# Experts' first products of k and v, moved from the fourth block of an iteration into the first two blocks of the next

**Profiler page.** How to read it: one execution, slowest core, us unless ns; L and a number is a source line. 1 busy time by engine, 2 the same in 40 slices (tenths; PEclk the granted TensorE clock), 3 DMA queues, 4 the chain that set the end, 5 groups by cost and what they waited for, 6 DMA issues and landing times.

```text
span 603.5 us, 14555 instructions
## 1 busy us (share of the span) xinstructions
PE 561.8 (93%) x6010; PEld 440.4 (73%) x6010; DVE 419.3 (69%) x1043; ACT 259.9 (43%) x513; POOL 241.2 (40%) x278
## 2 busy tenths in 40 slices
PE   6579989999999999999899999999999999999796
PEld 3367777877787877667677778687787877877585
DVE  6867897888797788648657667576475676574764
ACT  2345345364544554332543544434436335425242
POOL 6274537142351513265443543543433425516000
PEclk9869999999999999999999999999999999999999
DMA  8340532000000000000000001001010010010012
GB/s 304 93 163 2 172 114 71 2 10 1 11 2 11 2 1 2 2 1 1 3 2 1 2 1 33 1 2 33 2 33 1 1 34 1 1 32 2 2 33 62
DMA packets 10605, 18.81 MB, mean 31 GB/s; under 512 B 1902, under 2 KB 7966, under 8 KB 10541
## 3 DMA queue, kind: packets, MB, share of 16 engines
q1 hardware_dynamic: 9869, 17.84, 8.9%
q0 software_dynamic: 672, 0.05, 0.2%
HBM read 12.94 MB, written 3.74 MB: 28 GB/s over the span
## 4 chain that ended last, share of the span: by engine, by line
PE 80%; DVE 12%; ACT 3%; DMA 2%; issue 1%; SPq 0%; POOL 0%; ACTq 0%; DVEq 0%
PE psA L539 37%; PE psS L595 14%; PE psO L674 9%; PE psO L539 8%; PE psN L685 4%; DVE mtop L959 2%; DVE probs L951 2%; PE psN L695 2%; PE psS L613 2%; PE psA L549 2%; DMA xin<-in_xin 1%; PE psA L629 1%; ACT q_full L813 1%; DMA hid<-z 1%; PE psA L787 1%
## 5 line engine op out<-in xcount | busy, mean ns | idle before, releaser
L1232 POOL TENSOR_SCALAR q_half<-q_full,parity 128x456 f32<-128x456 f32 x62 | 88.4, 1437 | 103.7 <-ACT q_full L813 90.1
L951 DVE TENSOR_TENSOR probs<-psS,mask 114x912 f32<-114x912 f32 x64 | 67.8, 1100 | 15.5 <-PE psS L595 15.5
L959 DVE TENSOR_REDUCE mtop<-psS 114x8 f32<-114x912 f32 x64 | 67.9, 1102 | 10.9 <-PE psS L595 10.7
L833 ACT ACTIVATE probs<-psS 114x912 f32<-114x912 f32 x64 | 56.1, 929 | 21.1 <-PE psS L595 21.1
L595 PE MATMUL psS<-q_half,k_full 32*114 32x228 f32 x1024 | 63.5, 361 | 0.3 <-DVE k_full L944 0.3
L674 PE MATMUL psO<-probs,v_ext 114*32 114x114 f32 x2048 | 63.2, 264 | 0.0
L1232 POOL TENSOR_SCALAR k_half<-k_full,parity 128x456 f32<-128x456 f32 x32 | 45.2, 1426 | 41.2 <-ACT k_full L813 41.2
L847 ACT ACTIVATE avT<-psO 128x456 f32<-128x456 f32 x64 | 35.3, 551 | 55.3 <-PE psO L674 55.3
L674 PEld LDWEIGHTS psO<-probs,v_ext 114*32 114x32 f32 x2048 | 47.5, 109 | 13.3 <-issue 8.0
L595 PEld LDWEIGHTS psS<-q_half,k_full 32*114 32x114 f32 x1024 | 45.5, 172 | 7.0 <-issue 5.9
L1224 POOL TENSOR_TENSOR rstd<-ve,nhalf 114x4 f32<-114x4 f32 x16 | 16.9, 1054 | 81.5 <-DVE mneg L938 71.3
(11 more groups left out here) (255 smaller groups left out, 1398.2 us busy)
## 6 DMA issues: line engine op xcount, KB each, us to landing
xin<-in_xin SPq DMA_DIRECT2D x9, 896.0 KB, 5.6
out<-hid SPq DMA_DIRECT2D x7, 308.0 KB
hid<-z SPq DMA_DIRECT2D x9, 128.0 KB, 2.7
out<-hid SPq DMA_DIRECT2D x7, 144.0 KB
wraw<-in_w_proj SPq DMA_DIRECT2D x2, 384.0 KB, 3.6
rows<-in_rows SPq DMA_DIRECT2D x1, 512.0 KB, 6.9
gath<-in_coeff,idx POOLq DMA_INDIRECT x20, 3.4
out<-hid SPq DMA_DIRECT2D x4, 77.0 KB
```

The source lines that it names most:

```text
L833: nc.scalar.activation(of_pair(probs[s % 2], p), pair(p), ACT.Exp).then_inc(probs_ready.of(g).sem, 1)
L951: nc.vector.tensor_tensor(of_pair(probs[s % 2], p), pair(p), mask[:].unsqueeze(1).unsqueeze(1).broadcast_to([T, 2, SLOTS, T]), ALU.mult).t ...
L959: nc.vector.tensor_reduce(mtop[s][:, 2 * p:2 * p + 2], pair(p), AX.X, ALU.max).then_inc(max_done.sem, 1)
L1232: ins = nc.gpsimd.tensor_scalar(half[tensor][g % 2][:, cc, par], full[tensor][g % 2][:, cc], parity[:, par:par + 1], None, ALU.mult)
```

**Starting point.**

- time, median of 3 runs: 604.22 us (603.71 to 605.84)
- profiled execution, its own time: 605.70 us
- its span: 603.5 us
- TensorE matmuls (PE) busy: 561.8 us, 93%
- VectorE (DVE) busy: 419.3 us, 69%
- ScalarE (ACT) busy: 259.9 us, 43%
- GpSimd (POOL) busy: 241.2 us, 40%
- chain that ended last, by engine: PE 80%, DVE 12%, ACT 3%, DMA 2%

**Computes.**

```python
def _svd_moe(x, Wm, U, S, V, b, idx, gates):
    main = jnp.einsum('bsd,od->bso', x, Wm)
    Ug, Sg, Vg = (U[idx], S[idx], V[idx])
    xv = jnp.einsum('bsd,bkrd->bksr', x, Vg)        # the experts' first product
    xvs = xv * Sg[:, :, None, :]
    eo = jnp.einsum('bksr,bkor->bkso', xvs, Ug)
    expert = jnp.einsum('bkso,bk->bso', eo, gates)
    return main + expert + b
...
logits = relu(hidden_states.mean(axis=1) @ gw1.T + gb1) @ gw2.T + gb2
top_vals, top_idx = jax.lax.top_k(logits, 2)
gates = jax.nn.softmax(top_vals, axis=-1)
q = _svd_moe(hidden_states, qWm, ...) * SCALE       # k, v alike
attn = jax.nn.softmax(jnp.einsum('bhsd,bhtd->bhst', q, k), axis=-1)
ctx = jnp.einsum('bhst,bhtd->bhsd', attn, v)
out = _svd_moe(ctx, oWm, ...)
```

**Modification.** In iterations 6 to 13 the products `XV` of k (n = 1) and v (n = 2) for group i + 2 stood at the end of the fourth block. They now stand in the next iteration, where the same group has shift 1: k after `MT` in the first block, v after `MT` in the second, on TensorE and on VectorE alike. The product of q (n = 0) stays in the fourth block. The last iteration but one, whose table had no `XV`, gets both.

```diff
 MIXTURE_ORDER = dict(
     pe=(
         ("AV", 0, 0), ("S", 0, 1), ("OV", -1), ("QK", 1, 0), ("TN", 0, 0), ("OUT", -1, 3), ("M", 0, 2),
-        ("OM", -1, 0), ("TC", 0, 0), ("QK", 1, 1), ("MT", 0, 2), ("XT", 2),
+        ("OM", -1, 0), ("TC", 0, 0), ("QK", 1, 1), ("MT", 0, 2), ("XV", 1, 1), ("XT", 2),
         ("AV", 0, 1), ("S", 0, 2), ("QK", 1, 2), ("G", 2, 0), ("TN", 0, 1), ("OUT", 0, 0), ("M", 0, 3),
-        ("OM", -1, 1), ("TC", 0, 1), ("QK", 1, 3), ("MT", 0, 3),
+        ("OM", -1, 1), ("TC", 0, 1), ("QK", 1, 3), ("MT", 0, 3), ("XV", 1, 2),
...
         ("AV", 0, 3), ("S", 1, 0), ("G", 2, 2), ("XV", 2, 0), ("TN", 0, 3), ("OUT", 0, 2), ("M", 1, 1),
-        ("OM", -1, 3), ("TC", 0, 3), ("XV", 2, 1), ("XV", 2, 2), ("MT", 1, 1),
+        ("OM", -1, 3), ("TC", 0, 3), ("MT", 1, 1),
...
     dve=(
...
-        ("QK", 1, 1), ("MX", 0, 2), ("XT", 2),
+        ("QK", 1, 1), ("MX", 0, 2), ("XV", 1, 1), ("XT", 2),
...
-        ("MX", 0, 3),
+        ("MX", 0, 3), ("XV", 1, 2),
...
-        ("TC", 0, 3), ("XV", 2, 1), ("XV", 2, 2), ("MX", 1, 1),
+        ("TC", 0, 3), ("MX", 1, 1),
...
 BEFORE_LAST_ORDER = dict(
     pe=(
...
-        ("QK", 1, 1), ("MT", 0, 2),
+        ("QK", 1, 1), ("MT", 0, 2), ("XV", 1, 1),
         ("AV", 0, 1), ("S", 0, 2), ("QK", 1, 2), ("TN", 0, 1), ("M", 0, 3), ("OM", -1, 1), ("TC", 0, 1), ("QK", 1, 3),
-        ("MT", 0, 3),
+        ("MT", 0, 3), ("XV", 1, 2),
...
     dve=(
-        ("OV", -1), ("TN", 0, 0), ("M", 0, 2), ("OM", -1, 0), ("TC", 0, 0), ("MX", 0, 2),
-        ("TN", 0, 1), ("M", 0, 3), ("OM", -1, 1), ("TC", 0, 1), ("MX", 0, 3),
+        ("OV", -1), ("TN", 0, 0), ("M", 0, 2), ("OM", -1, 0), ("TC", 0, 0), ("MX", 0, 2), ("XV", 1, 1),
+        ("TN", 0, 1), ("M", 0, 3), ("OM", -1, 1), ("TC", 0, 1), ("MX", 0, 3), ("XV", 1, 2),
```

**Forecast.** The prediction took TensorE to bound the mixture iterations: 2.05 us in each of seven iterations, 14.4 us, plus 1.2 us in the iteration before the last, gave 604.2 + 15.6 = 619.8 us. It predicted 619 us, from 612 to 624.

**Outcome.** The edit cost 3.7% of the run time.

The changed kernel takes 626.41 us (median of 6 runs) against 604.78 us for the kernel before beside it: ratio 1.037, 95% interval 1.0325 to 1.0415. It is 21.6 us slower, and the prediction of 619 us (612 to 624) fell short. The profiled execution took 624.63 us, its span is 622.5 us against 603.5 us.

What follows compares the result with a forecast made beforehand.

Steps and rivals of the forecast that it cites:

- TensorE bounds the mixture iterations, so its own waits decide.: Mixture iterations: TensorE holds 80% of the chain of waits and issues almost without a break, so its waits decide.
- In the fourth block only 1.35 us come back, because the maxima's remainder is late.: Fourth block, transpose of the maxima: of 2.77 us some 1.35 come back; 1.35 us become a wait on VectorE.
- In the first block the second half of the input transpose waits 0.3 us.: First block: the input's second transpose waits for k's multiplication, about 0.66 us of VectorE, half of it covered: 0.3 us.
- In the second block v waits 0.6 us for k's eviction.: Second block: v gets the bank of k's second product, which ScalarE still evicts: 0.6 us of new wait.
- The products cost the same wherever they stand.: Moved products: the change removes no matmul; each first product stays six matmuls, 1.34 us of TensorE.
- The sum, 1.15 us lost in the fourth block + 0.3 us in the first + 0.6 us in the second = 2.05 us in an iteration.: Fourth, first and second block together: 2.05 us lost in each of seven iterations, 14.4 us.
- Iterations 6 to 8 and 14 like the others, with 1.2 us more in the last.: Whole run: 2.05 us in each of seven iterations; the iteration before the last gains two eviction waits, 1.2 us.

**Why the prediction had the direction but not the size.**

The main cause: the two products left a stretch that VectorE's queue ends and went into two stretches that TensorE's own work ends. The fourth block lost 2.6 us of TensorE work and 1.25 us of VectorE work in each iteration and became 1.27 us shorter; the first block grew by 1.87 us and the second by 2.14 us, 2.75 us in all for an iteration of the steady stretch, and 21.4 us over iterations 6 to 14, of which some 1.5 us go with one stretch at a lower granted clock. With k's and v's products cut from six matmuls to one, where they stood before the change, the fourth block kept its 9.36 us: TensorE's work was not what it cost.

Point by point:

- *TensorE bounds the mixture iterations, so its own waits decide.* Right for the first two blocks, not for the end of the fourth. The busy share of 93% is an average; in the fourth block VectorE ran without a wait from the maxima of the exchanged scores to their layout, and the next scores followed the layout by 0.15 us. The Trainium skill, "PSUM — Partial Sum Buffer", section "Engine vs sequencer instructions", says that VectorE's queue is strictly first in, first out. The traces agree: with v's product alone moved, the scores waited 0.67 us for the layout, which stood behind k's multiplication; with those two steps swapped on VectorE, and nothing else, the wait was gone, the first block 0.55 us shorter and the kernel at 612.9 us instead of 615.4 us.
- *In the fourth block only 1.35 us come back, because the maxima's remainder is late.* The size was right (1.27 us) and the reason half right. TensorE did wait 1.27 us for the remainder, but with v's product alone moved and k's left as cover, the block and the scores behind it still gave back only 0.69 us. What comes back is the multiplication on VectorE, some 0.6 us for each product that leaves. That is why moving k's product alone (615.3 us) and v's alone (615.4 us) cost about half of the double move each, against my expectation that the first to leave would be cheap.
- *In the first block the second half of the input transpose waits 0.3 us.* Right in kind, too small: the transpose took 1.43 us from its start to the next step instead of 0.93 us, 0.50 us more. The sum left out that VectorE's multiplication started at 428.20, after the row of k's last matmul ended (427.79 + 0.37 = 428.16), while TensorE had gone on to the transpose at 428.00.
- *In the second block v waits 0.6 us for k's eviction.* Right in kind: the time from the transpose of the maxima to the next start on TensorE went from 0.19 to 0.89 us, 0.70 us more. The Trainium skill, "Perfetto Trace Analysis", section "Optimization Strategy", says that the same gap coming again and again on the engine that should be full can mean too little PSUM for the next tile. The trace agrees: 0.63 us ahead of k's and of v's product, six times each, for a bank still being read. With both products put where they waited for no bank, the kernel took 621.2 us instead of 626.4 us, and a steady iteration cost 1.66 us instead of 2.75 us.
- *The products cost the same wherever they stand.* Right for k: 1.34 us from its start to the next step in the fourth block and 1.35 us in its new place. Not for v: 408.53 - 0.18 - 407.10 = 1.25 us behind k's product, in one row of twelve matmuls, but 1.44 us where it stands alone, 0.2 us more.
- *The sum, 1.15 us lost in the fourth block + 0.3 us in the first + 0.6 us in the second = 2.05 us in an iteration.* This is the step that failed, by the size of every term: measured 1.32 us (fourth block: the gap ahead of the transpose of the maxima grew from 0.18 to 1.50 us, counted from 0.13 us after the context transpose's start, where k's product started before) + 0.50 + 0.70 + 0.2 us for v's product = 2.72 us; the blocks say 2.75 us. Each wait was 0.1 to 0.2 us short, since it was counted from the end of one row to the end of another. A step starts some time after the row that releases it ends (the transpose 0.15 us after the remainder, 414.84 to 414.99), and TensorE can go on before its own row ends (0.19 us after the start of a transpose whose row lasts 0.26 us). Over five steady iterations that is 3.5 us.
- *Iterations 6 to 8 and 14 like the others, with 1.2 us more in the last.* Measured 7.6 us for the four, predicted 2 x 2.05 + 1.2 = 5.3 us. Iteration 14 was counted by its two eviction waits alone, but both products go into it, 2.7 us, while the fourth block of iteration 6 gives back only 1.35 us by the prediction's own terms: 1.3 us were left out, and measured the two iterations cost 4.36 - 2.03 = 2.3 us. Iterations 7 and 8 cost 5.3 us instead of 4.1 us, and here the prediction had no term for the clock: behind a wait of 3.00 us for the maxima's remainder TensorE's granted clock stood at 0.50 (1.2 GHz), and a stretch that took 2.34 us before took 3.85 us, 1.5 us more. Such falls also go with the spread of the runs: of the six of the changed kernel the shortest took 624.6 us at a mean granted clock of 0.981 and the longest 630.6 us at 0.973. What else sets the pace of iterations 7 and 8, and what makes the clock fall behind one wait and not behind another, was not tried.

**What to carry to other kernels.**

Before work is moved out of a stretch, look which queue runs there without a gap up to the step that the next stretch waits for: what comes back is the moved work's time on that engine, not on the one with the highest busy share. A step that takes turns on two banks waits for the reader of the step two turns earlier, so put it where that reader has something else to run under. And where an engine has slack on average, the order inside its queue can still be the limit: the step that another engine waits for goes first. That swap was measured with v's product moved; in the kernel before, with neither product moved, it was not tried.

**What was not expected of the hardware.**

The first of six 456-column matmuls held up the next one by 0.32 us (426.65 to 426.97), the following by 0.20 us (426.97 to 427.17). The wait ahead of it was not the reason: without a wait, behind the context transpose in the kernel before, the same matmul held up the next by 0.29 us (405.76 to 406.05), and v's first, straight behind k's last, by 0.21 us (407.10 to 407.31). TensorE's granted clock fell to 0.50 behind a wait of 3.00 us and once within 2 us after one of 1.26 us (ahead of iteration 11, with the products put where they wait for no bank), while the waits that the changed kernel has at the same place, 2.36 us in iteration 8 and 1.27 us in 9 to 13, were followed by none. And matmuls that leave a full stretch need not leave any time: 2.1 us of TensorE work taken out of each fourth block changed its length by 0.01 us.
